# A routed-expert kernel: the separate combine stage replaced by a scatter-add from the expert stage

**Profile.** How to read it: one execution, slowest core, us unless ns; L and a number is a source line. 1 busy time by engine, 2 the same in 40 slices (tenths; PEclk the granted TensorE clock), 3 DMA queues, 4 the chain that set the end, 5 groups by cost and what they waited for, 6 DMA issues and landing times. The chain is left out here.

```text
span 3975.2 us, 64478 instructions
## 1 busy us (share of the span) xinstructions
PE 3185.2 (80%) x17514; PEld 2637.4 (66%) x17514; DVE 2054.0 (52%) x5597; ACT 1130.3 (28%) x2983; POOL 1642.0 (41%) x2270
## 2 busy tenths in 40 slices
PE   8966455389999999999869999939999999998000
PEld 8952143267777777777669888838888888887000
DVE  1124489756767676676626666643333333332333
ACT  0013242233434434434334444412222222222000
POOL 0014234345555555555436777752111011000776
PEclk9976565579999999999989999969999999999555
DMA  6645364422222222221033333232232222221544
GB/s 206 221 132 159 107 162 124 104 61 56 69 54 70 54 55 69 53 70 28 23 72 83 82 85 91 72 84 79 60 90 59 65 83 66 64 60 55 137 135 132
DMA packets 307967, 351.07 MB, mean 88 GB/s; under 512 B 82524, under 2 KB 263517, under 8 KB 306837
## 3 DMA queue, kind: packets, MB, share of 16 engines
q1 hardware_dynamic: 232868, 230.32, 22.1%
q10 hardware_dynamic: 49937, 67.80, 4.9%
q0 software_dynamic: 25088, 52.07, 4.9%
HBM read 179.57 MB, written 166.73 MB: 87 GB/s over the span
## 5 line engine op out<-in xcount | busy, mean ns | idle before, releaser
L1741 POOL DMA_INDIRECT cb_f<-answers,cb_idx x224 | 225.1, 1005 | 302.5 <-DVE cb_idx L1754 234.2
L1644 DVE TENSOR_TENSOR ex_ht<-ex_sil,ex_bank 128x512 f32<-128x512 f32 x256 | 176.1, 688 | 333.2 <-ACT ex_sil L1617 333.2
L1682 PE MATMUL ex_bank<-ex_w,ex_ht 128*128 128x192 f32 x2048 | 342.9, 326 | 0.0
L1682 PEld LDWEIGHTS ex_bank<-ex_w,ex_ht 128*128 128x128 f32 x2048 | 336.0, 190 | 4.9
L1617 ACT ACTIVATE ex_sil<-ex_bank 128x512 f32<-128x512 f32 x256 | 153.3, 599 | 515.5 <-PE ex_bank L1671 515.5
L933 DVE SCALAR_TENSOR_TENSOR mx_cv<-mx_vb,mx_cw,mx_cv 128x120 f32<-128x120 f32 x1008 | 295.5, 347 | 0.0
L593 PE MATMUL kn_acc<-kn_ident,kn_ring 112*120 112x112 f32 x726 | 145.6, 370 | 169.7 <-DVE kn_ring L575 155.1
L1593 POOL DMA_DIRECT2D ex_w<-in_w x8 | 6.5, 815 | 630.4 <-PE ex_bank L1682 629.2
L813 POOL TENSOR_TENSOR mx_rn<-mx_rs,mx_half 120x12 f32<-120x12 f32 x112 | 257.3, 2297 | 21.1 <-POOL mx_rs L810 21.1
L1252 POOL DMA_INDIRECT slots<-ff_z,ff_sidx x224 | 227.8, 1017 | 91.2 <-issue 74.7
L1634 DVE CAST ex_zt_head<-ex_bank 128x512 fp32r<-128x512 f32 x128 | 82.5, 686 | 336.2 <-PE ex_bank L1655 336.2
(11 more groups left out here) (230 smaller groups left out, 7611.1 us busy)
## 6 DMA issues: line engine op xcount, KB each, us to landing
kern_rows<-st_kern SPq DMA_DIRECT2D x15, 2160.0 KB, 13.2
st_kern<-kern_rows SPq DMA_DIRECT2D x72, 450.0 KB, 4.1
slots<-tk_zeros ACTq DMA_DIRECT2D x8, 3072.0 KB, 11.2
ex_z<-slots SPq DMA_DIRECT2D x64, 384.0 KB, 3.8
answers<-ex_ans SPq DMA_DIRECT2D x64, 384.0 KB, 2.4
nm_h<-h_rows SPq DMA_DIRECT2D x28, 360.0 KB, 4.2
x_rows<-nm_x ACTq DMA_DIRECT2D x28, 360.0 KB, 4.7
x_t<-nm_xts ACTq DMA_DIRECT2D x28, 360.0 KB, 5.1
```

The source lines that it names most:

```text
L1682: ins = eng.matmul(o, ht[:, p, f, 128 * j:128 * j + 128], w2[:, px, f, :], start=(f == 0), stop=(f == NH - 1))
L1741: eng.indirect_dma_start(out=f[:, p, k, j, :], out_offset=None, in_=answers[:, :], in_offset=IndirectOffsetOnAxis(ap=idx[:, p, k, j:j + 1] ...
```

**Timings so far.**

| | before |
|---|---|
| time, median of 3 runs | 3981.44 us (3970.18 to 3986.59) |
| profiled execution: time, span | 3977.19 us, 3975.2 us |
| busy: TensorE (PE), VectorE (DVE) | 3185.2 us (80%), 2054.0 us (52%) |
| busy: ScalarE (ACT), GpSimd (POOL) | 1130.3 us (28%), 1642.0 us (41%) |
| granted TensorE clock, mean | 0.878 |

**Reference program.**

```python
logits = xf @ gate_w.T                        # xf: layernorm(h), N x 192
top_p, top_i = lax.top_k(softmax(logits), 2)
w = top_p / sum(top_p)                        # two weights per token
keep = pos < cap                              # pos: place in the expert's queue
buf[expert, pos] = xf                         # for every kept (token, choice)
z = rmsnorm(2.0 * buf) * norm_w
g, u = split(z @ w13.T)
y = buf + (silu(g) * u) @ w2.T
h = h + sum over 2 choices of (w * keep) * y[slot of the choice]
```

**Patch.** Combine, its stage, the `answers` and `h2_rows` buffers and `Route` are gone. Feed-forward now computes the two weights itself (with a power of e on GpSimd) and writes to the output the row without its experts' part, `alpha * h2 + beta`. Each slot row is 196 numbers wide: four numbers ahead of the 192 are the output row, the second choice's weight, the difference of the two weights, and the number of the first expert's slots. The expert stage reads them, works out each slot's weight, scales the answer by it on ScalarE, and GpSimd adds the answers to their output rows in HBM with four accumulating indirect DMAs per unit, and waits for them to land; empty slots go to 512 spare rows ahead of the output. The preparation of the experts' weights on GpSimd is cut into three parts that stand between the scatter-adds.

```diff
 # feed_forward
-        z = sb("z", [L, 2, GT4, D])
+        z = sb("z", [L, 2, GT4, SW])                     # SW = 4 + D
 # sync
-                    eng.wait_ge(e["h2"], done(g))
-                    eng.dma_start(row_tiles(h2_rows, g), h2[:, p, :, :]).then_inc(s_store[p], 16)
-                turns(eng, NG, [(0, load), (3, store)])
+                    eng.wait_ge(e["base"], done(g))
+                    eng.dma_start(row_tiles(out[SG:SG + N, :], g), o[:, p, :, :]).then_inc(s_store[p], 16)
+                turns(eng, NG, [(0, load), (6, store)])
 # gpsimd
+                def second(g, p, i):
+                    eng.wait_ge(e["gap"], done(g))
+                    eng.wait_ge(e["extras"], done(g - 2))
+                    settle(eng, sp.settled)
+                    eng.tensor_tensor(e2[:, p, :], euler[:, :], gap_all[:, bass.ds(g * GT4, GT4)], ALU.pow).then_inc(e["e2"], 1)
                 def scatter(g, p, i):
                     eng.wait_ge(e["sidx"], done(g))
+                    eng.wait_ge(e["extras"], done(g))
...
-                turns(eng, NG, [(0, scale), (2, norm), (5, scatter)])
+                turns(eng, NG, [(5, second), (0, scale), (2, norm), (5, scatter)])
 # vector
+                def weights(g, p, i):
+                    link = chain(eng, s_weight, 8 * g, settled=sp.settled)
+                    at = bass.ds(g * GT4, GT4)
+                    total_w, w0, w1, ws, alpha, beta = (wk[:, n, :] for n in range(6))
+                    eng.wait_ge(e["e2"], done(g))
+                    eng.wait_ge(e["sidx"], done(g))
+                    settle(eng, sp.settled)
+                    eng.tensor_copy(z[:, p, :, 0], row[:, at])
+                    link(eng.tensor_scalar(total_w, e2[:, p, :], 1.0, None, ALU.add))
+                    link(eng.reciprocal(w0, total_w))
+                    link(eng.tensor_tensor(w1, e2[:, p, :], w0, ALU.mult))
+                    eng.tensor_tensor(w0, w0, keep[:, 0, :], ALU.mult)
+                    link(eng.tensor_tensor(w1, w1, keep[:, 1, :], ALU.mult))
+                    eng.tensor_copy(z[:, p, :, 1], w1)
+                    eng.tensor_tensor(z[:, p, :, 2], w0, w1, ALU.subtract).then_inc(e["extras"], 1)
+                    link(eng.tensor_tensor(ws, w0, w1, ALU.add))
+                    link(eng.tensor_tensor(alpha, ws, rstd_all[:, at], ALU.mult))
+                    link(eng.scalar_tensor_tensor(beta, mean_all[:, at], -1.0, alpha, ALU.mult, ALU.mult))
+                    link(eng.tensor_scalar(alpha, alpha, 1.0, None, ALU.add))
+                    eng.wait_ge(s_store[p], AHEAD + 16 * i)
+                    for j in range(GT4):
+                        ins = eng.tensor_scalar(o[:, p, j, :], of(h2, g)[:, j, :], wk[:, 4, j:j + 1], wk[:, 5, j:j + 1], ALU.mult, ALU.add)
+                    ins.then_inc(e["base"], 1)
-                turns(eng, NG, [(3, centred), (1, xt_rest), (4, choose), (2, total), (5, places)], peeled=2)
+                turns(eng, NG, [(3, centred), (1, xt_rest), (4, choose), (2, total), (5, places), (5, weights)], peeled=2)
 # experts, sync
                 def load(u, p, i):
                     eng.wait_ge(e["z_mm"], done(u - 2))
-                    eng.dma_start(z[:, p, :, 0:D], group(slots, u)).then_inc(s_in[p], 16)
-                    eng.dma_start(z[:, p, :, D:256], group(slots, u)[:, :, 128:D]).then_inc(s_in[p], 16)
-                def store(u, p, i):
-                    eng.wait_ge(e["ans"], done(2 * u + 1))
-                    eng.dma_start(group(answers, u), ans[:, p, :, :]).then_inc(s_store[p], 16)
-                turns(eng, NE * per, [(0, load), (3, store)])
+                    eng.wait_ge(e["to"], done(u - 2))
+                    eng.dma_start(z[:, p, :, 0:SW], group(slots, u)).then_inc(s_in[p], 16)
+                    eng.dma_start(z[:, p, :, SW:EX + 256], group(slots, u)[:, :, EX + 128:SW]).then_inc(s_in[p], 16)
+                turns(eng, NE * per, [(0, load)])
 # experts, gpsimd (split is cut into scaled and split; fetch, scaled and split are called by ready)
+                def scatter(u, p):
+                    eng.wait_ge(e["to"], done(u))
+                    eng.wait_ge(e["ans"], done(2 * u + 1))
+                    settle(eng, sp.settled)
+                    for j in range(NJ):
+                        eng.indirect_dma_start(
+                            out=out[:, :], out_offset=IndirectOffsetOnAxis(ap=to[:, p, j:j + 1], axis=0),
+                            in_=ans[:, p, j, :], in_offset=None, bounds_check=SG + N - 1, oob_is_err=True,
+                            compute_op=ALU.add).then_inc(s_added, 16)
+                    eng.wait_ge(s_added, 16 * NJ * u + 16 * NJ)
+                    settle(eng, e["freed"])
+                scaled(0, 0)
+                split(0, 0)
+                scatter_turns(eng, scatter, 3, ready)
 # experts, scalar
                 def answer(u, p, i, x, px):
-                    eng.wait_ge(s_store[p], AHEAD + 16 * i)
-                    for j in range(2):
-                        eng.wait_ge(e["down"], done(2 * u + j))
-                        eng.activation(ans[:, p, 2 * j:2 * j + 2, :],
-                                       bank[6 + j][:, 0:2 * D].rearrange("t (j d) -> t j d", j=2), ACT.Copy).then_inc(e["ans"], 1)
+                    eng.wait_ge(e["to"], done(u))
+                    eng.wait_ge(e["freed"], done(u - 2))
+                    for j in range(NJ):
+                        if j % 2 == 0:
+                            eng.wait_ge(e["down"], done(2 * u + j // 2))
+                        ins = eng.activation(ans[:, p, j, :], bank[6 + j // 2][:, D * (j % 2):D * (j % 2) + D],
+                                             ACT.Copy, scale=weight[:, p, j:j + 1])
+                        if j % 2:
+                            ins.then_inc(e["ans"], 1)
 # experts, vector
-                expert_turns(eng, [(0, kept), (1, product)])
+                def weights(u, p, i, x, px):
+                    eng.wait_ge(s_in[p], 32 * i + 32)
+                    eng.wait_ge(e["freed"], done(u - 2))
+                    settle(eng, sp.settled)
+                    eng.scalar_tensor_tensor(weight[:, p, :], z[:, p, :, 3], first[:, bass.ds(x, 1)], z[:, p, :, 2],
+                                             ALU.is_equal, ALU.mult).then_inc(s_tlink, 1)
+                    eng.tensor_tensor(to[:, p, :], z[:, p, :, 0], trash[:, :], ALU.max)
+                    eng.wait_ge(s_tlink, u + 1)
+                    eng.tensor_tensor(weight[:, p, :], weight[:, p, :], z[:, p, :, 1], ALU.add).then_inc(e["to"], 1)
+                expert_turns(eng, [(0, kept), (1, product), (1, weights)])
+def scatter_turns(eng, scatter, lag, ready):
+    per = ES // SG
+    def expert(x, px, parts, first=False):
+        for q in range(4):
+            if q >= lag or not first:
+                scatter(x * per + (q - lag), (q - lag) % 2)
+            if 0 < q <= parts:
+                ready(x + 1, 1 - px, q - 1)
+        with eng.Fori(2, per // 2) as i:
+            for q in range(2):
+                scatter(x * per + (2 * i + (q - lag)), (q - lag) % 2)
...
-def combine(nc, sp, h2_rows, answers, out, rt):
...
```

More of the change, by code:

```diff
@@ L7 @@
+import math
 from contextlib import ExitStack
@@ L51 @@
 SG = 512
+EX = 4
+SW = EX + D
 LN_EPS = 1e-5
@@ L1104, in _, with feed_forward @@
                                           (3, gated)))
[L1107 to L1119, removed]
+def feed_forward(nc, sp, c, x2_rows, h_rows, slots, out):
     NF = FF // 128
@@ L1154, in feed_forward @@
         xts = [sb(f"xt_{n}", [K2, 2, 2, GW], F32R) for n in ("head", "rest")]
-        h2 = sb("h2", [L, 2, GT4, D])
+        h2 = sb("h2", [L, 4, GT4, D])
+        o = sb("o", [L, 2, GT4, D])
+        mean_all = sb("mean_all", [L, NT])
+        rstd_all = sb("rstd_all", [L, NT])
+        gap_all = sb("gap_all", [L, NT])
+        row = sb("row", [L, NT])
+        euler = sb("euler", [L, GT4])
+        e2 = sb("e2", [L, 2, GT4])
+        wk = sb("wk", [L, 6, GT4])
+        keep = sb("keep", [L, 2, GT4])
         st = sb("st", [L, 2, GT4, 6])
@@ L1187, in _ @@
                 for dst, name in ((ident, "ident"), (n2, "norm2"), (b1, "ff_b1"), (before, "before"), (ones, "ones"),
-                                  (valid, "valid"), (expert, "expert")):
+                                  (valid, "valid"), (expert, "expert"), (row, "row")):
                     eng.dma_start(dst[:, :], c[name]).then_inc(s_const, 16)
@@ L1212, in _ @@
                 eng.memset(run[:, GT4, :], 0.0).then_inc(s_mem, 1)
-                eng.wait_ge(s_mem, 2)
-                eng.wait_ge(s_const, 16 * 11)
+                eng.memset(euler[:, :], math.e).then_inc(s_mem, 1)
+                eng.wait_ge(s_mem, 3)
+                eng.wait_ge(s_const, 16 * 12)
                 def scale(g, p, i):
@@ L1318, in _, with of @@
                 rest(eng, w1s[1][:, :, :], w1[:, :, :], w1s[0][:, :, :]).then_inc(s_w, 1)
+                def of(buf, g):
```

(162 more changed lines are left out.)

36 lines of the change are left out of this document (19 added, 17 removed).

**Outcome.** Change in run time: -2.9%.

The changed kernel takes 3861.56 us (median of 4 runs, 3860.26 to 3864.05) beside 3978.93 us before (the median now has a fourth run of the kernel before in it): ratio 0.9706, 95% interval 0.9685 to 0.9728, about 117 us faster. The prediction was 3783 us. The profiled execution took 3861.86 us, its span is 3860.1 us and its mean granted clock 0.897.

What follows compares the result with a forecast made beforehand. The prediction took TensorE to fill feed-forward and the experts, and to do nothing in combine. Sum: 3981 - 311 (combine) + 75 (late loads) + 8 (end) + 30 (feed-forward) = 3783 us; 3700 to 3890 in eight of ten cases.

Steps and rivals of the forecast that it cites:

- the whole combine stage would go: Combine stage at the kernel's end: nothing overlaps GpSimd's 224 gathers, so the change removes its 311 us.
- late loads: Experts, 64 units: each load of a unit's rows lands about 1.2 us late, 75 us in all.
- the end of the experts: End of the expert stage: the last scatter-add adds some 8 us.
- 30 in feed-forward: Feed-forward: added VectorE operations, a power and a wait on GpSimd; about 1 us per group shows, 30 us.
- the forecast chain: Experts, last product to next transposes (3.7 us): three VectorE operations, one 0.56 us issue, 3.6 us landing, 4.9 us in all.
- the scatter-adds hide: Experts: four issues 1.39 us apart and a 2.9 us landing end before the next weights are wanted.
- the prediction's strongest way to end slower: Experts: scatter-adds take 8 us longer than gathers, weights and loads wait 6 us per unit; near 4,050 us; slower 0.07.

**Why the prediction was right on the direction and the range, and short on what came back.**

**That the whole combine stage would go** was right: nothing else ran beside it, and its 311 us went. The kernel got only 117 us faster because 204 us came back in the two stages ahead, where 113 us were forecast (75 for late loads, 8 for the end of the experts, 30 in feed-forward).

**The main cause of what came back: the load of a unit's rows lost its lead.** Before, it was issued a unit ahead; now its buffer comes free only when the weights of an earlier unit have been computed from it, behind that unit's last product. The prediction had this chain, and said that the load lands 1.2 us late in every unit. The mechanism was right, and between changes of experts so was its size: a unit takes 16.3 us where it took 15.2 us. The size was helped by luck: the forecast chain counted one issue where there are two, 0.73 us apart, and made up for it with operations and a landing that were too long (4.9 us forecast from product to transposes, 4.6 us measured). The proof is the kernel in which the four extra numbers are copied out of the load's buffer, so that the load waits for that copy alone: it takes 3744.35 us in place of 3861.56 us, and from the first to the last transposes that open a unit the experts take 953.0 us, where they took 952.5 us before the change and 1077.1 us with it. So all of the 124.6 us that TensorE lost there hang on the late load.

**The term that was mis-sized is the experts'**, 83 us by the forecast (75 for the late loads, 8 for the end) and 147 us measured. By the distances between transposes in the changed kernel, the late loads cost about 65 us by themselves, 1.1 us in each unit. The rest is what the forecast lacked:

- A late load meets what is issued beside it; about 45 us. At six changes of experts GpSimd fetches the next weights (1 MB) when a scatter-add has landed. In four of them the weights that free the load's buffer wait for that same landing, so that fetch and load go out within 0.2 us; in the other two the fetch is 1.1 us ahead. The load then took 6.4 to 8.4 us to land in place of 3.3 us, TensorE idled 4.0 to 6.6 us and began the next unit at the lower clock (0.85 granted over one such unit). With the fetch left out the span of the transposes is 44 us less and the kernel takes 3823.6 us. By the Trainium skill, "DMA: Bandwidth & Descriptors", section "Queues, rings and completion order", each DMA engine takes turns between the queues it has work for, a packet at a time; that agrees with the longer landing, and no run here shows the turns themselves.
- GpSimd's preparation of an expert's weights delays VectorE's weights, and through them the load: one or two units of about 17.1 us per change, some 7 us in all. In most of them VectorE's first operation on the weights takes 0.9 to 1.0 us in place of 0.22 us while GpSimd works; in others the weights wait some 0.5 us for a late scatter-add. The first units of the stage, where the third unit's transposes wait 8.0 us for their load, cost another 7 us.
- The end: from the last transposes to the end of the stage 55 us in place of 37 us, where 8 us more were forecast. The last two scatter-adds run one after the other, four issues of 1.55 us at 1.85 us spacing and a landing of 3.5 us each; the price had been taken from the gathers (1.0 us and 2.9 us). Another 4 us lie ahead of the first transposes.

**That the scatter-adds hide** was right between changes of experts, and it is what the prediction's strongest way to end slower denied: a scatter-add some 8 us longer than a gather, for which weights and loads wait in every unit. That 8 us came from no row, and its sum doesn't come out: 6 us in each of 64 units, in place of the 75 us, gives near 4,090 us and not 4,050. Measured, the four scatter-adds of a unit take 9.1 us from first issue to landing, where four gathers take 6.8 us (3 x 1.29 + 2.9). With plain writes in place of the accumulation units between changes stayed at 16.1 to 16.5 us; the 44 us that this saved came from the changes of experts, where the fetch then went out 4.2 to 5.3 us ahead of the load. At four of the changes of experts the scatter-adds don't hide in the changed kernel, as the first point has it. With the load early, the weights still waited for scatter-adds (49 us in all), and no time was lost.

**Feed-forward was forecast at 30 us and cost 51 to 57 us**, about 2 us per group where 1 us was forecast. The step that failed is the room on GpSimd: the forecast read its 411 busy of 550 us as slack. It had almost none, as between its operations lie mostly issue gaps of 0.2 to 0.3 us and short waits. In the changed kernel it has a power of 1.05 us more per group, 29.6 us in all, and waits 76.0 us for VectorE where it waited 47.4 us: 58 us together, about what the stage grew by. Of either, about half came back when it was taken away. Without the wait for the new weights (1.6 to 2.0 us in a group) the stage is 13 to 19 us shorter; without the power as well, another 16 us. Other waits for VectorE took their place, and the 21 us that then stay are as much as those waits exceed the ones before the change. That VectorE's added operations make them is likely; no run takes them away.

**What to carry to other kernels.**

When numbers that are read late ride in a buffer that is loaded ahead, the buffer comes free only after that late reader, and the load can no longer go out ahead: copy the few numbers out (0.17 us here) and release the buffer (117 us here). Look at what each load waits for after a change, and at what else that same event releases; a load that an engine is waiting for can pay for what is issued beside it (4.0 to 6.6 us a time here), while the same fetch cost nothing when the load was early. An engine whose busy share is 75% may be nearly full, if its idle time is made of gaps between its own issues.

**What the runs showed of the hardware.**

- An accumulating indirect DMA of 128 rows of 768 bytes to HBM holds GpSimd 1.55 us and lands in 3.5 us (median); the same as a plain write holds it 0.98 us and lands in 2.3 us.
- A load of 128 KB that landed in 3.3 us took 8.2 to 8.4 us when a 1 MB fetch from another engine's queue was issued within 0.2 us of it, and 6.4 to 6.8 us when the fetch went out 1.1 us ahead; issued 4.7 to 5.3 us after that fetch, it landed in 3.2 to 3.5 us.
- A gap of 6.4 us in TensorE's work, behind 47 us at a granted clock of 1.00 (3020 to 3067 us, 43.5 us of them busy), was followed by matmuls at the lower of the two levels, 1.2 GHz (0.63 us where 0.39 us is usual). Behind all six gaps of 4.0 to 6.6 us the granted clock of the next 6 to 8 us was 0.61 to 0.79; gaps of 0.7 to 1.7 us per unit left it at 1.00 (3008 to 3060 us of the kernel without the fetch).
- A VectorE operation on 128 x 4 numbers that took 0.22 us took 0.94 to 1.04 us, and once 1.96 us, where it ran beside GpSimd's operations on 128 x 1024 numbers.
- A power on 120 x 4 numbers took GpSimd 1.05 us, a product of two such tiles 0.20 us.
